# Lead scores of an attention and mixture-of-experts block: queries in partitions on 64-row tiles, maxima read from two PSUM banks

## The diff under test

Lead scores now have queries in partitions. A step u covers 16 queries of all heads: two content matmuls on 64-row tiles (8 heads each, into two banks), then four matmuls on 64x64 tiles that add the relative part, each over all 512 keys. DVE reduces both banks at once to `col_max`; ACT's copies, DVE's halves and PE's turns of `key_max` are gone. POOL makes the operands in eight large operations ahead of the tail instead of three for each group in it. The 32 steps lie in 15 slots (3, 3, then 2 each), and the maxima are turned and negated in slot 15 instead of 18. The spread of the routing weights is now two column-tile matmuls into the bank that the tail's steps use, with waits on their readers; down products lag one slot more, with three buffers each for `gated` and `inner`. The order of dimensions in q, k and the stacks changes with it, and so do the access patterns of the stack loads.

```diff
-NLEAD = 2
-TURN_BANK, TAIL_BANK = 2, 3
+NPAIR = 2
+QL = 16
+NL = S // QL
+TAIL_BANK, OUT_BANK = 6, 4
...
+        LEADS = [3, 3] + [2] * 13
...
+            def content_operands(b):
+                pool.wait_ge(scores_a, ONE + NL * b)
+                for part in range(N_OPS):
+                    js = slice(part * S // HD // N_OPS, (part + 1) * S // HD // N_OPS)
+                    pool.tensor_tensor(content_op[:, js],
...
-            def copy_scores(b, g, tiles):
...
-                    act.copy(copied[:, g % NCOPY, kb, :], bank[(KB * g + kb) % NLEAD]).then_inc(scores_copied, 1)
...
-            def group_halves(b, g):
...
-            def group_reduce(b, g):
...
+            def lead_maxima(b, u):
+                if u == 0:
                     dve.wait_ge(col_max_turned, ONE + b)
+                dve.wait_ge(scores_a, ONE + NL * b + u + 1)
+                pair = 2 * (u % NPAIR)
+                dve.tensor_reduce(col_max[:, :, u], ps[:, pair:pair + 2, :], AX_X, ALU.max).then_inc(group_maxima, 1)
...
+            def lead_scores(b, u):
...
+                else:
+                    pe.wait_ge(group_maxima, NL * b + u - NPAIR + 1)
+                    pe.nop(nofuse=True)
+                pair = 2 * (u % NPAIR)
+                for s in range(2):
+                    rows = slice(SLOT * s, SLOT * (s + 1))
+                    pe.matmul(bank[pair + s],
+                              content_op[rows, 2 * u:2 * u + 2].rearrange("p c a i -> p (c a i)"),
+                              k_pc[rows, 0, :], start=True, stop=False, tile_position=(SLOT * s, 0),
+                              skip_group_check=True)
+                for c in range(2):
+                    j = 2 * u + c
+                    t0 = S - 1 - HD * j
+                    for s in range(2):
+                        rows = slice(SLOT * s, SLOT * (s + 1))
+                        last = pe.matmul(ps[SLOT * c:SLOT * (c + 1), pair + s, :],
+                                         rel_op[rows, j].rearrange("p a i -> p (a i)"),
+                                         rel_lead[rows, t0:t0 + S], start=False, stop=True,
+                                         tile_position=(SLOT * s, SLOT * c), skip_group_check=True)
+                last.then_inc(scores_a, 1)
...
+            def spread_block(f, n, reader, count):
+                pe.wait_ge(reader, count)
+                pe.nop(nofuse=True)
+                if n >= 1:
+                    pe.wait_ge(inner_done, ONE + BLK * f + n)
+                    pe.nop(nofuse=True)
+                for e in range(2):
+                    last = pe.matmul(bank[TAIL_BANK][I * e:I * (e + 1), :],
+                                     sel[:, 2 * n + e:2 * n + e + 1].broadcast_to([3 * E, I]), combine_t[:],
+                                     start=True, stop=True, tile_position=(0, I * e), skip_group_check=True)
...
-                    if feed and 1 <= n <= BLK:
-                        down_block(b - 1, n - 1)
-                    if maxima_next and LAG <= k < NG + LAG:
-                        turn_maxima(b + 1, k - LAG)
-                    if maxima_next and k == NG + LAG:
+                    if feed and 2 <= n < BLK + 2:
+                        down_block(b - 1, n - 2)
+                    if maxima_next and k == TURN_AT:
                         turn_col_max(b + 1)
```

More of the change, by code:

```diff
@@ L66 @@
 QU = QG * UNIT
-NGATED = 2
-NCOPY = 2
+NGATED = 3
+NINNER = 3
 ONE = 1
@@ L129, in build @@
         linear_den = sb("linear_den", [P, KB, H])
[L132 to L138, removed]
+        lead = sb("lead", [P, HP, S // HD], BF16)
+        content_op = sb("content_op", [P, S // HD, HP, HD], BF16)
+        rel_op = sb("rel_op", [P, S // HD, HP, HD], BF16)
+        col_max = sb("col_max", [P, 2, NL], BF16)
+        max_rows = sb("max_rows", [2 * NL, P], BF16)
         v_ones = sb("v_ones", [P, KB, H, 32])
@@ L278, in build @@
         ACT_AT = dict(comb=4, attn=5, h2=13, route=16)
-        DVE_AT = dict(comb=1, hand=3, residual=8, norm=10, rank=17, choose=20, weigh=23)
+        DVE_AT = dict(comb=1, hand=3, residual=7, norm=10, rank=17, choose=20, weigh=23)
+        LEADS = [3, 3] + [2] * 13
+        LEAD_AT = [sum(LEADS[:k]) for k in range(len(LEADS) + 1)]
+        if LEAD_AT[-1] != NL:
+            raise ValueError(f"NL is {LEAD_AT[-1]}")
+        TURN_AT = len(LEADS)
         FIRST_BLOCK = 1
@@ L334, in load_stacks, with issue @@
                 sp.wait_ge(scores_b, ONE + KB * NG * b)
+                issued = 0
+                def issue(dst, src):
+                    nonlocal issued
+                    sp.dma_start(dst, src).then_inc(stacks_in, 16)
+                    issued += 1
                 for s in range(2):
@@ L342, in load_stacks @@
                         for dst, keys in ((kst, k_dram[0]), (kst_far, k_dram[1])):
[L343 to L347, removed]
+                            issue(dst[rows].rearrange("p a q -> p (a q)"),
+                                  keys[pk:pk + n].rearrange("r (s d a) q -> s r d (a q)", d=HD, s=2)[s])
+                        for t in range(2):
+                            issue(qrel[rows, HP * t:HP * (t + 1), :].rearrange("p h q -> p (h q)"),
+                                  q_dram[1 + s, pq].rearrange("(t d a) q -> t d (a q)", d=HD, t=2)[t].unsqueeze(
+                                      0).broadcast_to([n, HD, HP * S]))
+                if issued != N_STACK:
+                    raise ValueError(f"N_STACK is {issued}")
             def load_maxima(b):
@@ L418, in query_copies @@
                     pool.tensor_copy(dst[:, :, parity:S:2], q_pc[:, :, parity:S:2]).then_inc(q_copies_done, 1)
[L420 to L434, removed]
+            def content_operands(b):
[3 more added lines that the diff above has]
+                    pool.tensor_tensor(content_op[:, js],
+                                       q_pc[:, 0, :].rearrange("p (j i) -> p j i", i=HD)[:, js].unsqueeze(2).broadcast_to(
+                                           [P, S // HD // N_OPS, HP, HD]),
+                                       ownb[:].unsqueeze(1).unsqueeze(3).broadcast_to([P, S // HD // N_OPS, HP, HD]),
+                                       ALU.mult).then_inc(content_ready, 1)
@@ new lines, in rel_operands @@
+            def rel_operands(b):
+                pool.wait_ge(lead_in, 16 * (b + 1))
+                for part in range(N_OPS):
+                    js = slice(part * S // HD // N_OPS, (part + 1) * S // HD // N_OPS)
+                    pool.tensor_tensor(rel_op[:, js],
+                                       lead[:, :, js].rearrange("p a j -> p j a").unsqueeze(3).broadcast_to(
+                                           [P, S // HD // N_OPS, HP, HD]),
+                                       ownb[:].unsqueeze(1).unsqueeze(1).broadcast_to([P, S // HD // N_OPS, HP, HD]),
+                                       ALU.mult).then_inc(rel_ready, 1)
@@ L447, in _ @@
             pool.wait_ge(masks_ready, 1)
-            for g in range(NG):
-                group_operands(0, g)
+            content_operands(0)
+            rel_operands(0)
             pool.wait_ge(experts_hi, 1)
@@ L453, in _, with one_batch @@
             pool.tensor_tensor(wu_lo[:], wu32, wu_hi[:], ALU.subtract).then_inc(consts_ready, 1)
[L454 to L461, removed]
+            def one_batch(b, feed):
+                first_norm(b + 1)
+                query_copies(b + 1)
+                content_operands(b + 1)
+                rel_operands(b + 1)
+                for k in range(SLOTS):
+                    if k == SECOND_NORM:
+                        second_norm(b)
+            one_batch(0, False)
+            with pool.Fori(1, B - 1) as t:
+                one_batch(t, True)
+            for k in range(SLOTS):
+                if k == SECOND_NORM:
+                    second_norm(B - 1)
         @block.scalar
@@ L908, in after_attend @@
                     steps(3 * k)
-                    if maxima_next and 1 <= k <= NG:
-                        group_halves(b + 1, k - 1)
+                    if maxima_next and k < len(LEADS):
+                        for u in range(LEAD_AT[k], LEAD_AT[k + 1]):
+                            lead_maxima(b + 1, u)
+                    if maxima_next and k == TURN_AT:
+                        negate_maxima(b + 1)
                     steps(3 * k + 1)
-                    if maxima_next and LAG <= k < NG + LAG:
-                        group_reduce(b + 1, k - LAG)
-                    if maxima_next and k == NG + LAG:
-                        negate_maxima(b + 1)
                     if feed and 0 <= n <= BLK:
                         gate_block(b - 1, n)
-                    steps(3 * k + 2)
                     if feed and 0 <= n < BLK:
                         weigh_block(b - 1, n)
+                    steps(3 * k + 2)
                 split(b, feed)
@@ L936, in _ @@
             dve.tensor_copy(rel_lead[:], rel_lead32).then_inc(rel_lead_ready, 1)
```

(117 more changed lines are left out.)

154 lines of the change are left out of this document (66 added, 88 removed).

## The program it belongs to

```python
h = layernorm(x) * (1 + ca) + sa
scores = einsum('bhqd,bhkd->bhqk', q, k) + einsum('bhqd,qkd->bhqk', q, rel_emb[clip(q - k)])
attn = softmax(scores / sqrt(8))                # needs a maximum for each query and head
combined = gate * (attn @ v) + (1 - gate) * (sigma_q @ M) / (sigma_q @ z + 1e-6)
x = x + ga * (combined @ Wo.T + bo)
h = layernorm(x) * (1 + cb) + sb
combine = weights of the 8 best of 32 experts, from 4 of 8 groups (sigmoid router)
x = x + gb * (sum over experts of (silu(h Wg) * (h Wu) * combine) @ Wd + shared expert)
```

## Where the time went without the edit

| | |
|---|---|
| median of 3 runs | 1384.19 us (1380.43 to 1393.47) |
| profiled execution | 1377.94 us, its span 1376.1 us |
| PE, DVE, ACT, POOL busy | 1138.9, 724.4, 756.0, 372.0 us |
| `copied` by ACT, 128x512 | 512 times, 589 ns each |
| `gated` by DVE (L768), 128x512 | 136 times, 684 ns each |
| `inner` by DVE (L776), 128x512 | 128 times, 692 ns each |
| PE idle before L1045, for `max_rows_by_slot` | 30.6 us in all |

### One profiled run, no edit

One profiled execution on the slowest core, in us unless ns is written; L12 is line 12 of the kernel. 1 busy time (PEld: TensorE's weight loads), 2 busy tenths in 40 slices (PEclk: granted clock), 3 DMA queues, 4 the chain that ended last, 5 costly groups with the idle time before them and its releaser, 6 DMA issues. The chain is left out here.

```text
span 1376.1 us, 37217 instructions
## 1 busy us (share of the span) xinstructions
PE 1138.9 (83%) x14673; PEld 739.7 (54%) x14724; DVE 724.4 (53%) x1575; ACT 756.0 (55%) x1301; POOL 372.0 (27%) x428
## 2 busy tenths in 40 slices
PE   2556966898779989798798988799897987988898
PEld 1325733675457645575456754576455754566455
DVE  7784278226852377335862268523773358601654
ACT  1574665666447655465546664476554655465322
POOL 5681155014412144012420144111440124200000
PEclk9997998899999999999999999999999999999999
DMA  4520241025002230023200250022300242000000
GB/s 162 121 60 10 68 90 33 12 67 102 22 19 68 42 79 4 20 68 69 55 1 21 67 96 27 19 68 38 76 12 20 68 71 54 1 11 11 0 8 8
DMA packets 73627, 63.62 MB, mean 46 GB/s; under 512 B 23793, under 2 KB 71921, under 8 KB 72305
## 3 DMA queue, kind: packets, MB, share of 16 engines
q1 hardware_dynamic: 73456, 61.17, 18.8%
HBM read 42.14 MB, written 19.01 MB: 44 GB/s over the span
## 5 line engine op out<-in xcount | busy, mean ns | idle before, releaser
L501 ACT CAST copied<-ps 128x512 bf16<-128x512 f32 x512 | 283.7, 589 | 208.5 <-PE ps L1018 103.5
L511 ACT ACTIVATE probs<-ps 128x512 f32<-128x512 f32 x512 | 294.1, 598 | 171.4 <-PE ps L1052 142.4
L427 POOL TENSOR_TENSOR content_op<-q_pc,ownb 128x512 bf16<-128x512 bf16 x128 | 140.6, 1098 | 484.2 <-PE ps L1014 262.9
L1052 PE MATMUL ps<-qrel,rel 128*128 128x32 bf16 x5120 | 210.7, 194 | 0.0
L1052 PEld LDWEIGHTS ps<-qrel,rel 128*128 128x128 bf16 x5120 | 182.4, 103 | 0.0
L1045 PE MATMUL ps<-qst,kst 128*128 128x64 bf16 x2560 | 138.2, 200 | 49.5 <-DMA qst<-max_rows_by_slot 30.6
L431 POOL TENSOR_TENSOR rel_op<-lead,ownb 128x256 bf16<-128x256 bf16 x256 | 178.1, 716 | 0.0
L1045 PEld LDWEIGHTS ps<-qst,kst 128*128 128x128 bf16 x2560 | 104.4, 102 | 110.1 <-issue 70.4
L1068 PE MATMUL ps<-probs,v_ones 128*32 128x256 f32 x2048 | 158.6, 390 | 2.7 <-ACT probs L511 1.7
L755 DVE TENSOR_REDUCE col_max<-ps 128x4 bf16<-128x512 bf16 x128 | 89.2, 697 | 101.7 <-PE ps L966 101.7
L1131 PE MATMUL ps<-probs,wd 128*128 128x512 f32 x272 | 140.8, 598 | 1.7 <-DVE probs L768 1.7
(11 more groups left out here) (172 smaller groups left out, 1577.6 us busy)
## 6 DMA issues: line engine op xcount, KB each, us to landing
qst<-q_pieces SPq DMA_DIRECT2D x96, 64.0 KB
qrel<-q_pieces SPq DMA_DIRECT2D x16, 384.0 KB
qrel<-q_pieces SPq DMA_DIRECT2D x16, 256.0 KB
q_pieces<-q_pc SPq DMA_DIRECT2D x8, 384.0 KB, 4.4
k_pieces<-k_pc SPq DMA_DIRECT2D x8, 384.0 KB, 4.9
q_pieces<-q_even SPq DMA_DIRECT2D x8, 384.0 KB, 3.6
q_pieces<-q_odd SPq DMA_DIRECT2D x8, 384.0 KB, 4.4
k_pieces<-far_pc SPq DMA_DIRECT2D x8, 384.0 KB, 5.5
```

The lines of the kernel that those rows point to most:

```text
L427: pool.tensor_tensor(content_op[:, g % 2, :].rearrange("p (h q) -> p h q", q=QG), q_pc[:, 0, QG * g:QG * (g + 1)].unsqueeze(1).broadcast_t ...
L501: act.copy(copied[:, g % NCOPY, kb, :], bank[(KB * g + kb) % NLEAD]).then_inc(scores_copied, 1)
L511: act.activation(probs[:, u % 2, :, q0:q0 + QG], bank[n % NT].rearrange("p (h q) -> p h q", q=QG), ACT.Exp, scale=SCORE_SCALE).then_inc(ex ...
L1052: last = pe.matmul(by_query[:, :, j:j + 2], rel[:, t0:t0 + P], qrel[:, :, q0:q0 + 2], start=False, stop=(j == QG - 2), skip_group_check=True)
```

## On the chip

| | before | after |
|---|---|---|
| median | 1384.18 us (4 runs, 1380.43 to 1393.47) | 1406.59 us (4 runs, 1403.85 to 1408.87) |
| span of the profiled execution | 1376.1 us | 1406.8 us |
| PE, DVE, ACT, POOL busy | 1138.9, 724.4, 756.0, 372.0 us | 1189.9, 806.9, 484.8, 188.5 us |

The account below looks back on a forecast made before the run. The prediction took PE to fill the tail's steady slots. It summed 3 us from slots and 4 us from the vanished DMA wait, times seven, to 49 us off, and forecast 1338 us, range 1285 to 1405 us.

Parts of the forecast that it names:

- sharing the tail's bank gives part of that back early on. I count 3 us.: Tail slots: 0.1 to 0.3 us gained each, 2 to 4 us a tail, less some early loss; 3 us counted.
- The prediction's sum: Whole kernel: 3 us from slots plus 4 us from the DMA wait, times seven, 49 us off.
- The price of tile shapes: PE's steady tail slot: seven changes of tile shape at some 0.1 us each, slot about 4.0 us.
- The last expert pass: End of the kernel: claimed to stay about as long.
- The wait for the maxima: Before each attention: PE's 3.98 us wait for the maxima's DMA should vanish, for seven batches, counted as 4 us each.
- The lead-in: Start of the kernel: claimed to stay about as long.
- PE and not ACT limited the steady slots: Steady tail slots of 4.27 us: PE fills them, so removing ACT's copies lifts no limit.
- The strongest way to the other side: Leads on PE: row tiles run serially, slot about 5.8 us, kernel about 1490 us; slower by over 1% had 0.21.
- DVE's reduction: Leads on DVE: 32 reductions of 1,024 elements, estimated at 1.23 us each from 697 ns for 512, 39 us.

## Review

### Why the prediction was wrong

Forecast were 1338 us (1285 to 1405) and a faster kernel; measured were 1406.59 us and a slower one, ratio 1.0167. In what follows, a tail is the stretch behind a batch's attention, cut into slots; a main tail is one of the six that hold both the next batch's rough scores (the leads) and the expert blocks of the batch before; the spread is the product that lays out an expert block's routing weights.

**The main cause.** The change made room for the leads by moving the spread into the bank that the tail's own steps use, in two column tiles, and put three lead reductions ahead of the heads on DVE. So the output projection waited for heads joined late and then for the first expert block, and began 17.3 us after the tail's start instead of 9.1 us. With an earlier order at this place (heads joined after one reduction, projection ahead of the first spread), and nothing else, the kernel took 1381.41 us against 1380.3 of before, ratio 1.0002. With the spread as one full matmul instead, and nothing else, it took 1391.59 us, ratio 1.0067. With both, 1357.09 us, ratio 0.9825. So mending the order alone gives back about 21 us and mending the spread alone about 11 us, each known to some 6 us. Both together give 46 us, 13 us (uncertain by 8) above the sum, against a loss of 22 us. With both mended the new layout is 23 us faster than the kernel before.

Neither wait of the chain is the cause alone. With only the heads joined earlier the kernel took 1397.15 us, with only the projection earlier 1412.45 us (1380.77 us of before at both): where one wait was taken away, PE idled for 2.4 or 2.5 us at the other. Nor did PE idle more in all. In the first main tail it was idle for 14.1 us, before for 15.9 us, while its busy time grew from 77.69 to 84.09 us. The new layout did save idle time, 1.8 us here, and the earlier order would save 2.3 us more (14.1 to 11.8 us in the second main tail). Set against that are the changes of tile shape and a lower granted clock (0.86 and 0.67 in the first 20 us, before 1.00), both of which make the work itself longer.

**The step that failed first** was "sharing the tail's bank gives part of that back early on. I count 3 us." A wait on a shared bank was priced as part of a small gain, with no look at what stood in PE's queue behind it. The six main tails became about 4 us longer instead of 3 us shorter. A gain of this size was there to be had: with both costs mended, the tails are 90.5 to 91.6 us long, where before the change they were 93.5 to 94.5 us. The prediction's sum also counted 3 us in seven tails, though only six have expert blocks, and 49 us off the median of before is 1335 us, not the 1338 us forecast.

**The price of tile shapes was too low.** The prediction counted seven changes of tile shape in a slot at 0.1 us, a price for which it had no row, and a slot of 4.0 us. There are eight, and the slot was 4.50 us. One full spread matmul in place of two column tiles leaves out two changes and gave 4.20 us, 0.15 us each, with the second spread matmul's own time counted in; issuing leads in pairs left out three and gave 4.08 us, 0.14 us each, with the same matmuls. The last expert pass, which has no leads, shows the same: 46.2 us before, 50.2 us with the tiled spread, 46.1 us with the full one. The forecast that this pass would stay as long was wrong for that reason. Pairing the leads is no remedy: the whole kernel took 1443.49 us, since the stretch from its first to its eighth expert block grew from 44.4 to 51.3 us.

**The wait for the maxima was not 28 us of gain.** The prediction took PE's 3.98 us of idling before an attention stage, put down to the DMA that loads the maxima, as time that vanishes in seven batches when the DMA comes earlier. It did come earlier, and PE still idled for 3.14 to 3.68 us at each of the five turns of the loop over batches, with no releaser in the profile. At the attention behind the loop the gap did go, from 3.80 us to nothing, and at the first entry of the loop it fell from 6.06 to 3.83 us. So two waits lay on top of each other: one for the maxima and one at the loop's turn. The term was worth about 9.5 us (3.5 us at the five turns, from 4.14 to 3.45 us on average, 3.8 us behind the loop, 2.2 us at the first entry), not 28. What PE does in those 3.5 us was not tested; that it is the return to the loop's start fits the place where it is missing.

**The lead-in** was said to stay as long and took 5.4 us more. In both kernels the first attention waits for the table `rel`, which DVE makes behind the first batch's lead maxima; these are negated at 110.79 us instead of 98.15 us, and attention starts at 118.89 us instead of 113.40. The difference shrinks on the way because DVE makes the table faster after the change: its first two instructions take 0.68 and 0.49 us, before 3.45 and 4.87 us.

**What held.** PE and not ACT limited the steady slots: ACT lost 271 us of work in all, and they became longer, 4.50 instead of 4.27 us. The strongest way to the other side, row tiles one after the other, did not happen: four matmuls on 64x64 tiles took 0.34 us, one untiled takes 0.22 us. DVE's reduction was estimated at 1.23 us from 697 ns for half the elements and measured at 1227 ns. The Trainium skill (TensorEngine Tiling (Array Packing), "Key Properties") says that different tiles work in parallel and that changing the tiling mode drains the engine. The trace agrees with the first by the 0.34 us. The 0.14 to 0.15 us at each change fit the second, though no run shows the draining itself.

**What stays open.** The clock's share of the loss was not isolated, since no run held the waits fixed and changed the clock alone. Two comparisons allow an estimate. Tails of one and the same kernel (the one with only the heads joined early) took 94.86 us at a granted clock of 0.98 and 97.43 us at 0.93. Executions of the kernel before took 1375.8 to 1380.3 us at 0.965 to 0.969 and 1387.7 to 1388.8 us at 0.953, about 7 us for each hundredth. The changed kernel ran at 0.943 to 0.952, before at 0.965 in the median. By this some 12 us of the loss of 22 may be the clock, but only some 4 us of the 21 that the earlier order gave back (0.950 to 0.957).

The last tail, without leads, is 67.6 us long instead of 61.6, with PE busy for 57.2 us instead of 51.0. The full spread brings it only to 65.7 us: PE's work falls to 52.7 us, but its idle time rises from 10.3 to 13.0 us. With both edits it is 65.0 us, and what is left was not isolated. Nor were the later down products, or the placing of three leads in each of the first two slots, tested by themselves.

### What to carry to other kernels

When a change moves work into a buffer that a serial chain also uses, write down the queue of each in-order engine around that place and ask what stands behind the wait. Here two waits of about 2.5 us stood in series, and mending one of them alone gave 6 us or nothing where both gave 21. A wait put down to one releaser is only worth the distance to the next one under it: look for an instance of the same place where the releaser is early. Small tiles that run side by side still cost about 0.15 us at each change of shape here, so count changes and not only columns.

### What the runs showed of the hardware

- Four 64x64 matmuls of 512 columns, in four tiles and two banks, take 0.34 us from their first start to the next untiled matmul, and two of 64 rows by 128 columns 0.32 us; one untiled matmul of 512 columns takes 0.22 us. A second group of the same shape right behind the first adds only 0.21 to 0.22 us.
- After PE had idled for 2.50 us and for 2.41 us, records of 512-column matmuls were 0.60 to 0.64 us instead of 0.40 us long for some microseconds, and the granted clock of the stretch was 0.67: between the levels of 2.4 GHz and 1.2 GHz, the lower for most of it. The length of one wait did not decide it. In the kernel before, such slow matmuls followed a wait of 1.37 us in one of six tails and not in the others, and none followed a wait of 2.39 us in the last tail; with the earlier order they came after waits of at most 1.07 us.
- At the turn of the loop PE idled for 3.14 to 3.68 us though its operands were loaded, and not at the attention stage behind the loop.
